# GpSimd's side work placed behind routing, and a reordered memory stage, in a six-stage transformer kernel

### What does this kernel compute?

```python
x = x + 0.5 * ffn(norm(x))          # 8 experts of rank 16, the best 2 per row      "ffn_a"
x = x + linear_attention(norm(x))   # 32 heads of 128, decaying state               "lin"
x = x + 0.5 * ffn(norm(x))          #                                                "ffn_b"
x = x + 0.5 * memory(norm(x))       # 128 slots, the best 8 per row                 "mem_a"
x = x + attention(norm(x))          # 32 heads of 16, 8 key heads                   "att"
x = x + 0.5 * memory(norm(x))       #                                                "mem_b"

def ffn(x):
    result = x @ W_base.T + b_base
    probs = softmax(x @ W_gate.T); top_p, top_i = top_k(probs, 2); top_p /= top_p.sum()
    route_w = (one_hot(top_i) * top_p[..., None]).sum(-2)
    return result + ((x @ A.T) * route_w) @ B.T

def memory(x):
    scores = (x @ Wq.T @ Wr.T) @ (keys @ Wr.T).T / sqrt(48) + log_rel
    top = top_k(scores, 8)
    w = softmax over top of (x @ Wq.T) @ keys.T / sqrt(64) + log_rel
    aux = (w @ values[top]) @ Wvd.T @ Wvu.T
    learned = gelu(x @ Wu1.T + bu1) @ Wu2.T + bu2
    u = clip(log1p(var) / mean(log1p(var)) * 0.5 + sigmoid(learned) * 2.5, 0, 5)
    gate = sigmoid(gate_w1 * clip((u - 0.5) / 1.5, 0, 1) + gate_bias); gate[gate < 0.05] = 0
    return x + gate[..., None] * aux
```

### What was edited?

- Feed-forward stages: GpSimd starts its weight splits (ffn_a) and the last four residual additions of lin only after the first group's norms. What it did before its third or fifteenth tile (weight splits, scaling) is cut into pieces, each of which waits for the routing result hw of a pair. VectorE's statistics of tiles 10 to 15 are spread over pairs 1 to 3, and the halving of the bias and the bound of the first head's weights come later.
- Memory stages: the bias row goes through one more matmul per tile onto the scores in PSUM (ones times brow_r, where partitions 0 and 32 hold the high and the low part), ScalarE copies the scores to rg, one pair earlier in its program than VectorE read them, and ScalarE's norms of the pair after next come behind the tanh and the softmax weights.
- All pair loops of these stages are written out.

```diff
+        brow_r = sb("brow_r", [P, 384], F32R, where=tctx)
...
+        def pairs(pair, at=None):
+
+            for q in range(-1, NP + 1):
                 if at:
                     at(q)
                 pair(q, q % 2)
...
             def grouped(q):
                 if q == 0:
                     stats_act(act, phase, *GROUPS[1], 1)
+                if q == 3:
+                    stats_act(act, phase, *GROUPS[2], 2)
                 if at:
                     at(q)
-
-            def rest():
-                stats_act(act, phase, *GROUPS[2], 2)
-                act.wait_ge(sem("norm"), past(phase, "norm") + 3)
             stats_act(act, phase, *GROUPS[0], 0)
             first_norms_act(act, phase)
             if between:
                 between()
-            pairs(act, None, 0, pair, grouped, rest)
...
-        def ffn_pool(pool, phase, before_last=None, past_first=None):
-            def tile(t, s, first, last):
-                if not first:
+            pairs(pair, grouped)
+
+        def ffn_pool(pool, phase, extra):
+
+            for t in range(NT):
+                if t >= 2:
                     pool.wait_ge(sem("x"), past(phase, "x") + t - 1)
-                pool.tensor_tensor(xb[:, s, :], x[:, t, :], hb[:, :], ALU.add).then_inc(sem("xb"), 1)
-
-            tiles(pool, None, 0, tile, before_last, past_first)
+                pool.tensor_tensor(xb[:, t % 2, :], x[:, t, :], hb[:, :], ALU.add).then_inc(sem("xb"), 1)
+                if t % 2 == 1:
+                    pool.wait_ge(sem("hw"), past(phase, "hw") + t // 2 + 1)
+                    extra(t // 2)
 
         def ffn_dve(dve, chain, phase, ready, at=None, last=None):
-            def group(n, counted):
-
-                for t in counted:
+            def counted(lo, hi):
+
+                for t in range(lo, hi):
                     ready(t)
                     bn_dve(dve, phase, t)
-                if n is not None:
-                    stats_sums(dve, chain, phase, *GROUPS[n], n, 2 if n == 2 else 0)
-                    stats_root(dve, chain, phase, *GROUPS[n], n)
 
             def grouped(q):
                 if q == 0:
-                    group(1, range(7, 10))
+                    counted(7, 10)
+                    stats_sums(dve, chain, phase, *GROUPS[1], 1)
+                    stats_root(dve, chain, phase, *GROUPS[1], 1)
+                if q == 1:
+                    counted(10, 13)
+                if q == 2:
+                    counted(13, NT)
+                    stats_sums(dve, chain, phase, *GROUPS[2], 2, 2)
+                if q == 3:
+                    stats_root(dve, chain, phase, *GROUPS[2], 2)
                 if at:
                     at(q)
...
-            if q == NP - 2:
+            if q == 5:
                 for kind in (QQ, KK, VV):
                     whi_act(act, kind, 0, None)
-            if q == NP - 1:
+            if q == 6:
                 for kind in (SS, GG, 4):
                     whi_act(act, kind, 0, None)
...
                 biggest_dve(dve, 0)
+            if q == 1:
                 bound_dve(dve, chain, 0, bank[7][:, 0:2])
                 scale_dve(dve, chain, 0)
...
         def scaled_pool(pool, chain, n):
+            scaled_kinds_pool(pool, n, range(4))
+            summed_pool(pool, chain, n)
+
+        def scaled_kinds_pool(pool, n, kinds):
             pool.wait_ge(sem("w_scale"), n + 1)
-            for kind in range(4):
+            for kind in kinds:
                 apart(pool, sem("apart_pool"))
                 pool.tensor_scalar(w_raw[:, kind, :, :], w_raw[:, kind, :, :], w_up[:, 0:1], None,
                                    ALU.mult).then_inc(sem("w_scaled"), 1)
...
-        def first_weights_pool(pool, chain):
-
-            for kind in (QQ, KK, VV, SS, GG, 4):
+        def first_weights_pool(pool, chain, q):
+
+            if q in (1, 2):
+                scaled_kinds_pool(pool, 0, (2 * q - 2, 2 * q - 1))
+            if q == 3:
+                summed_pool(pool, chain, 0)
+            for kind in {5: (QQ, KK, VV), 6: (SS, GG, 4)}.get(q, ()):
                 wlo_pool(pool, kind, 0)
+
+        def ffn_b_pool(pool, q):
+
+            if q == 1:
+                split_lo_pool(pool, MEM_SPLITS, "mem")
+            if q in (3, 4, 5, 6):
+                split_lo_pool(pool, ATT_SPLITS, "att", q - 3)
...
                 if t % CH == 0:
                     pool.wait_ge(sem(f"x_loaded{t // CH}"), 48)
+                if t == NT - CH:
+                    pool.wait_ge(sem("norm"), past("ffn_b", "norm") + 1)
...
         def ffn_b_act(act, q):
-            if q == 0:
+            if q == 1:
                 act.wait_ge(act_steps, 2 * KC)
                 for raw, hi, _ in MEM_SPLITS:
                     act.activation(hi, raw, ACT.Copy).then_inc(sem("mem_hi"), 1)
-            if q == NP - 2:
+            if q == 3:
                 split_att_act(act)
...
-                        mm = product_pe(pe, MEM_A[r][:, s, 0:384], s, w1_hi, w1_lo, 0, 384, XT_HI[r], XT_LO[r])
+                        product_pe(pe, MEM_A[r][:, s, 0:384], s, w1_hi, w1_lo, 0, 384, XT_HI[r], XT_LO[r], stop=False)
+                        mm = pe.matmul(MEM_A[r][:, s, 0:384], ones[:, :].bitcast(F32R), brow_r[:, :],
+                                       start=False, stop=True)
...
         def mem_act(act, phase):
+            def read(q, r):
+
+                act.wait_ge(sem("used"), past(phase, "used") + q + 1)
+                if not fixed_below(q, 2):
+                    act.wait_ge(sem("pr"), past(phase, "pr") + q - 1)
+                    act.wait_ge(sem("gelu"), past(phase, "gelu") + q - 1)
+                act.activation(rg[:, r, :, :], MEM_A[r][:, :, 0:384], ACT.Copy).then_inc(sem("read"), 1)
...
-                if exists(q + 2, NP):
+                if q < 1 and exists(q + 2, NP):
                     norms_act(act, q + 2)
...
                     act.activation(prt[:, 1 - r, :, :], MEM_A[1 - r][:, :, 384:512], ACT.Copy).then_inc(sem("prt"), 1)
+                    if exists(q + 2, NP):
+                        norms_act(act, q + 2)
                     act.wait_ge(sem("learned"), past(phase, "learned") + q)
                     act.activation(th1[:, 1 - r, :], lrn[:, 1 - r, :], ACT.Tanh, scale=0.5).then_inc(sem("t1"), 1)
-
+                if exists(q, NP):
+                    read(q, r)
+                if exists(q - 1, NP):
                     for s in (0, 1):
...
             def route(q, r):
-                dve.wait_ge(sem("used"), past(phase, "used") + q + 1)
-                if not fixed_below(q, 2):
-                    dve.wait_ge(sem("pr"), past(phase, "pr") + q - 1)
-                    dve.wait_ge(sem("gelu"), past(phase, "gelu") + q - 1)
-                dve.tensor_tensor(rg[:, r, :, :], MEM_A[r][:, :, 0:384], brow[:, :].unsqueeze(1).to_broadcast([P, 2, 384]),
-                                  ALU.add).then_inc(sem("read"), 1)
                 dve.wait_ge(sem("read"), past(phase, "read") + q + 1)
...
+        def bias_dve(dve, chain):
+
+            chain(dve.tensor_copy(brow_r[:, :], brow[:, :]))
+            chain(dve.tensor_tensor(brow[:, :], brow[:, :], brow_r[:, :].bitcast(F32), ALU.subtract))
+            chain(dve.tensor_scalar(brow[:, :], brow[:, :], ident[:, 32:33], None, ALU.mult))
+            chain(dve.scalar_tensor_tensor(brow_r[:, :], brow_r[:, :].bitcast(F32), ident[:, 0:1], brow[:, :],
+                                           ALU.mult, ALU.add))
+
         def ffn_b_dve(dve, chain, q):
+            if q == 5:
+                bias_dve(dve, chain)
...
             chain = Chain(pool, pool_steps)
+            pool.wait_ge(sem("norm"), past("ffn_a", "norm") + 1)
             split_lo_pool(pool, FFN_SPLITS, "ffn")
             pool.wait_ge(sem("hb_ready"), 1)
-            ffn_pool(pool, "ffn_a", lambda: first_weights_pool(pool, chain), lambda: scaled_pool(pool, chain, 0))
+            ffn_pool(pool, "ffn_a", lambda q: first_weights_pool(pool, chain, q))
             enter(pool, "lin")
             lin_pool(pool, chain)
             enter(pool, "ffn_b")
-            ffn_pool(pool, "ffn_b", lambda: split_lo_pool(pool, ATT_SPLITS, "att"),
-                     lambda: split_lo_pool(pool, MEM_SPLITS, "mem"))
+            ffn_pool(pool, "ffn_b", lambda q: ffn_b_pool(pool, q))
...
-            dve.wait_ge(sem("ffn_loaded"), 64)
-            chain(dve.tensor_scalar(hb[:, :], hb[:, :], 0.5, None, ALU.mult))
-            dve.sem_inc(sem("hb_ready"), 1)
-            ffn_dve(dve, chain, "ffn_a", lambda t: dve.wait_ge(sem(f"x_loaded{t // 4}"), 16),
+
+            def next_of_x(t):
+                if t == GROUPS[0][1]:
+                    dve.wait_ge(sem("ffn_loaded"), 64)
+                    chain(dve.tensor_scalar(hb[:, :], hb[:, :], 0.5, None, ALU.mult))
+                    dve.sem_inc(sem("hb_ready"), 1)
+                dve.wait_ge(sem(f"x_loaded{t // 4}"), 16)
+            ffn_dve(dve, chain, "ffn_a", next_of_x,
...
```

(46 more changed lines are left out.)

### What did one profiled run look like?

The page is one execution under the profiler, slowest core; times in us unless marked ns, Lnnn a source line. Parts: engine busy times, 40 slices in busy tenths (PEclk is TensorE's granted clock), DMA queues, the critical chain, the costliest instruction groups (busy, mean ns, idle before and its releaser), DMA issues.

```text
span 3444.7 us, 79052 instructions
## 1 busy us (share of the span) xinstructions
PE 3195.1 (93%) x25774; PEld 2415.4 (70%) x25774; DVE 2430.9 (71%) x4421; ACT 1637.5 (48%) x3098; POOL 1059.6 (31%) x1149
## 2 busy tenths in 40 slices
PE   6899999999999999999999999989787888888876
PEld 5688888888888888888888888877573222222234
DVE  5766666666666666666666666677778888888956
ACT  3443333433333333333343333343533888888874
POOL 3453323423433432342343343342431000000014
PEclk9999999999999999999999999989987999999988
DMA  2100000000000000000000000020000111111001
GB/s 104 53 15 20 17 30 20 17 30 20 17 30 20 17 28 19 20 17 30 20 17 30 20 17 30 17 86 1 1 4 21 24 24 24 24 24 24 21 1 49
DMA packets 42671, 86.39 MB, mean 25 GB/s; under 512 B 12480, under 2 KB 17280, under 8 KB 38112
## 3 DMA queue, kind: packets, MB, share of 16 engines
q1 hardware_dynamic: 42016, 83.32, 7.8%
q10 hardware_dynamic: 576, 2.10, 0.2%
HBM read 60.99 MB, written 8.39 MB: 20 GB/s over the span
## 4 chain that ended last, share of the span: by engine, by line
PE 78%; DVE 9%; issue 4%; ACT 4%; SPq 2%; POOL 1%; DMA 1%; DVEq 0%; ACTq 0%; POOLq 0%
PE psum L764 19%; PE psum L739 17%; PE psum L844 10%; PE psum L433 6%; DVE m L2074 4%; PE psum L1989 4%; PE psum L830 3%; PE psum L871 3%; PE psum L2009 3%; PE psum L825 3%; PE psum L873 3%; ACT pp L2036 2%; PE psum L806 2%; PE psum L1944 1%; SPq L2170 1%
## 5 line engine op out<-in xcount | busy, mean ns | idle before, releaser
L2074 DVE TENSOR_REDUCE m<-psum 128x1 f32<-128x1024 f32 x512 | 595.7, 1216 | 68.9 <-PE psum L1944 62.8
L1003 ACT ACTIVATE kvt<-psum,w_down 128x512 f32<-128x512 f32 x256 | 175.9, 687 | 929.8 <-PE psum L764 929.7
L2036 ACT ACTIVATE pp<-psum 128x512 f32<-128x512 f32 x1024 | 556.3, 597 | 75.0 <-PE psum L2009 52.6
L1191 DVE TENSOR_TENSOR x<-psum,x 128x512 f32<-128x512 f32 x512 | 342.2, 689 | 89.0 <-PE psum L844 64.6
L1989 PE MATMUL psum<-pp,vst 128*32 128x256 f32 (+1 forms) x3840 | 323.7, 409 | 15.5 <-ACT xb L2044 14.1
L1264 POOL TENSOR_SCALAR w_raw<-w_raw,w_up 128x512 f32<-128x512 f32 x132 | 225.6, 1724 | 334.0 <-DVE w_up L1073 334.0
L764 PE MATMUL psum<-w_lo,xa_hi 128*128 128x256 f16 x2048 | 312.0, 275 | 0.0
L764 PE MATMUL psum<-w_hi,xa_hi 128*128 128x256 f16 x2048 | 308.2, 273 | 0.0
L764 PE MATMUL psum<-w_hi,xa_lo 128*128 128x256 f16 x2048 | 307.9, 273 | 0.0
L1313 POOL TENSOR_TENSOR sq<-sq,at 128x512 f32<-128x512 f32 x128 | 171.2, 1338 | 436.1 <-ACT at L1038 427.6
L764 PEld LDWEIGHTS psum<-w_lo,xa_hi 128*128 128x128 f16 x2048 | 181.0, 98 | 88.3 <-issue 70.6
(11 more groups left out here) (290 smaller groups left out, 7304.5 us busy)
## 6 DMA issues: line engine op xcount, KB each, us to landing
w_raw<-in_w_heads SPq DMA_DIRECT2D x33, 1024.0 KB, 4.9
ow_raw<-in_ow_heads SPq DMA_DIRECT2D x32, 256.0 KB, 2.6
qst<-qkt_hi SPq DMA_DIRECT2D x256, 32.0 KB, 1.9
x<-in_x SPq DMA_DIRECT2D x4, 1024.0 KB, 14.3
dt_tab<-in_decay SPq DMA_DIRECT2D x32, 128.0 KB, 2.0
x_kept<-x SPq DMA_DIRECT2D x4, 1024.0 KB, 4.3
x_in<-x_kept SPq DMA_DIRECT2D x4, 1024.0 KB, 9.1
qst<-qkt_lo SPq DMA_DIRECT2D x128, 32.0 KB, 2.0
```

The lines of the kernel that those rows point to most:

```text
L1003: act.activation(kvt[:, r, 2 * half:2 * half + 2, :, :], PKV[half].rearrange("p (c a n) -> p c a n", c=2, a=2), ACT.Silu, scale=w_down[:, ...
L1191: dve.tensor_tensor(x[:, tt, :], OUTP[c % 2][:, :], x[:, tt, :], ALU.add)\
L2036: act.activation(pp[:, 4 * (st % 2) + i, :], ST[(4 * st + i) % 3][:, :], ACT.Exp, scale=1.0 / float(np.sqrt(HD))).then_inc(sem("probs"), 1)
L2074: dve.tensor_reduce(m1[:, col:col + 1], SB[slot_of(d, i)].rearrange("p h n -> p (h n)"), AX, ALU.max).then_inc(sem("max_read"), 1)
```

### How long did it take before?

| | us |
|---|---|
| median of 3 runs | 3442.11 (3438.79 to 3450.03) |
| profiled execution, its own time | 3446.78 |
| its span | 3444.7 |
| busy in the span: TensorE | 3195.1 (93%) |
| VectorE | 2430.9 (71%) |
| ScalarE | 1637.5 (48%) |
| GpSimd | 1059.6 (31%) |

### Did it help?

Change in run time: -0.47%.

| | us |
|---|---|
| before, median of 6 runs | 3443.69 (3438.79 to 3450.03) |
| after, median of 6 runs | 3428.54 (3426.57 to 3435.07) |
| ratio, after to before | 0.9953, 95% interval 0.9939 to 0.9966 |
| span of the profiled execution | 3444.7 before, 3433.0 after |

What follows compares the result with a forecast made beforehand. TensorE was taken to set the pace mid-stage in the feed-forward stages, VectorE's small operations, slowed by GpSimd, at their ends; 6 + 5 + 7 + 3 + 12 = 33 us off 3442 gave 3409 us, between 3392 and 3428 us.

Steps and rivals of the forecast that it cites:

- the 33 us forecast: Whole kernel: sum of the terms 6 + 5 + 7 + 3 + 12 us, off 3442 us.
- GpSimd off the small operations' way: Feed-forward stages: wide GpSimd operations slow VectorE's small ones on the path; holding GpSimd back gives 6 + 5 + 7 + 3 us.
- 5 us had been counted: Second feed-forward stage's start: five statistics operations lose about 1.0 us each beside GpSimd's additions.
- 6 us had been counted: First feed-forward stage's start: 4 us for the 4.23 us operation, 1 us each for two more, bias halving moved away.
- 3 or 4 us had been counted: Last routed pairs of the feed-forward stages: two to four slowed operations each, 4 and 3 us.
- the 3 us counted for spread statistics and the bound: Feed-forward stages: spreading the statistics and moving the first head's bound give some 3 us.
- Forecast 18 us from making the norms behind the tanh: Memory stages: tanh no longer waits 1.51 us for two norms, in about six of eight pairs, twice: 18 us.
- a limit seen in GpSimd's round: Memory stages: GpSimd's ring, gate input to cubic to gelu, stops the shortening early; with bias matmuls, 12 us counted.
- The score read: Memory stages: the 0.95 us read moves from VectorE to ScalarE, earlier in the round, where slack was seen.
- The rival, scores and bias on ScalarE's and TensorE's round: Memory stages: score copy delays tanh, 0.95 and 0.4 us in 16 pairs, 22 us; feed-forward gains absent; 3464 us; slower 0.04.

### Why was the prediction right in its direction and wrong in its size?

**The main cause of the outcome, and the step that failed.** The prediction summed the edited stages and put the attention stage, as untouched, at nothing. That step failed. The edited stages gave 49 us and the linear stage 1.5 us, more than the 33 us forecast, but attention took 38.8 us longer (864.7 us against 825.9 us). That left 11.7 us between the profiled executions and 15 us between the medians (3443.69 to 3428.54 us). Attention lost its time to the fetching of TensorE's instructions. Its loop has 1709 instructions by a count of the compiled program. Before the change nothing was fetched on that instruction queue from 2811 to 3247 us; after it, 34 packets came between 2850 and 3200 us, the branch back to the loop's start took 3.4 to 4.0 us in five turns instead of 0.21 us, with TensorE standing still, and the granted clock fell to the lower level, 1.2 GHz, after the stop at 2779 us (the mean over the stage was 0.92 instead of 0.95).

By the windows TensorE's matmuls, the same 6576, were busy for 22.8 us longer (738.19 against 715.38 us), which goes with the clock, and the engine was idle for 16.0 us longer, which is about what the five branches took; as the ends of matmuls are modelled, this split is rough.

What decides is where the loop lies: with 90 idle instructions (180 waits already met) at the head of TensorE's program, the changed kernel ran in 3398.60 us, with attention at 829.8 us and no fetches between 2850 and 3200 us; with the same 90 in the kernel of before, which has none of the change, the time rose from 3443.53 to 3482.53 us and attention to 863.6 us. The change had put some 655 instructions ahead of that loop, by writing out pair loops and adding bias matmuls; the two kernels that kept the loop resident (it ran turn after turn without a fetch) have it at places that differ by some 745, nearly three times 256, and the two that did not lie some 143 and 90 beyond a multiple of 256 from the place of before. With the loop back in place the kernel had gained 45 us, so the sum over the edited stages was too low as well, by 12 us.

The Trainium skill, Runtime: NRT & Kernel Launch, section Instruction fetch mechanics, gives TensorE a store of 128 KiB of instructions, filled in blocks of 16 KiB or 256 instructions. By an estimate from that page and the count, the loop of about 6.7 blocks touches seven or eight of them, depending on where it starts. The two shifted runs agree with it. Eight such blocks would just fill that store, yet the changed kernel fetched nine in a turn (2877 to 2965 us); why the loop doesn't stay when it touches eight is open. The same section says that crossing a block's boundary costs little since the next page is fetched ahead; inside straight code no run here shows otherwise. It also says that a taken branch whose target lies outside the current window of two pages has to wait for a fetch. The branches of 3.4 to 4.9 us in the two kernels that fetched in the loop agree with it; in the other two the branch led back over the same 1709 instructions, more than six blocks, in 0.21 or 0.22 us and without a fetch, so for TensorE the measurement speaks against a window of two pages.

**GpSimd off the small operations' way: mechanism right, sum close, its parts partly by luck.** Forecast 21 us for both feed-forward stages, measured 10.5 + 12.9 = 23.4 us. Small VectorE operations went from 1.18 us to 0.17 us where GpSimd now pauses. Taking only the two pauses away cost 3.8 us in the first stage and 4.7 us in the second, where 5 us had been counted. In the first stage 6 us had been counted for the pause together with the bias halving moved away, and the first norms came 6.8 us earlier (at 17.92 instead of 24.71 us). The rest of the second stage's gain came in two pairs: in the last but one, where the attention weights' splits had stood (11.1 us instead of 15.5 us between the last products, 3 or 4 us had been counted), and in the third, where the chain had gone through VectorE's eight statistics operations of 4.76 us that are now spread (11.1 instead of 14.9 us). That alone is more than the 3 us counted for spread statistics and the bound in both stages. At the end of the first stage, where 3 or 4 us had been counted as well, the last pair became only 0.8 us shorter (8.4 instead of 9.2 us); there the gain lay ahead of the first pair's last product, which came 9.4 us earlier. The splits, the statistics and the bound were not put back one by one, so their shares are read from the traces alone.

**Memory stages: mechanism right, size too small.** Forecast 18 us from making the norms behind the tanh, cut to 12 us for a limit seen in GpSimd's round and for the bias matmuls. Measured: 13.2 + 12.4 = 25.6 us. The norms alone put back ahead of the tanh made the stages 6.7 and 6.8 us longer, so that term was 13.5 us, close to the 12 us. The limit in GpSimd's round did not show in the middle pairs: their chain of waits goes from x through TensorE's product and transposes, the high part, the tanh, the gelu and VectorE back to x, 8.78 us a pair, and not through GpSimd's gate input and cubic. What was missing were two other terms. The score read, which had been given nothing, cost 9.0 us when it was put back on VectorE in the first memory stage, where the chain then goes through VectorE's statistics and the read, and 2.2 us in the last; put back on top of the norms it cost 4.2 and 0.6 us. With both put back 2.3 and 5.0 us of the gain stayed, a part that the prediction did not have at all: in the pairs before the last the same operations came 10.16 us apart as written-out code and 10.80 us apart in the hardware loop, where 0.81 us of sequencer work lay on the chain. Some 2 of the 5.0 us are a difference between executions: in the kernel of before with only the 90 idle instructions added, whose memory stages are the same, the last one took 105.9 us instead of 108.0 us.

**The rival, scores and bias on ScalarE's and TensorE's round: wrong.** In the first memory stage the chain of waits goes through neither the copy of 0.81 us nor the bias matmuls of 0.34 us each, in the last only around 3350 us; the stages they are in got shorter by 12 to 13 us.

### What carries over to other kernels?

A stage that a change doesn't touch can still move: when code grows or shrinks ahead of a long hardware loop, compare the instruction packets in the page's DMA part and the stages' lengths, not the sum alone. If a loop of some 1700 TensorE instructions starts to fetch in every turn, some tens of instructions put where that engine idles can bring it back (here 90 instructions, 30 us), and the margin has to be looked at again after each edit. And before a gain is cut for a limit of another engine, add up that engine's round: here it had room down to 8.78 us a pair. Short loops, too, have a price of their own that writing them out takes off the chain (here some 0.6 us a pair), while the longer code moves what stands behind it.

### What did the runs show of the hardware that was not expected?

- The place of a loop in TensorE's instruction stream was worth 39.0 us of 3443.53 us, with the same work and the same data. A branch back over 1709 instructions took 0.21 us where nothing had to be fetched and up to 4.9 us where it had.
- A stop of 3.31 us for instructions was followed by 0.64 us instead of 0.38 us for the same pair of matmuls: the clock fell behind the stop, so a fetch costs more than its own length.
- A VectorE operation on [128x4] took 4.42 us beside one GpSimd split of 4.51 us, and 0.17 us alone.
